# Reordering VectorE and TensorE work in the first stage of a four-stage sequence kernel

## What was changed

The same calls are made with the same operands; only their order in three lists is another. On VectorE `normalize(C * s - 1)` stands before `scan(C * s)` instead of behind it, and each `gating` stands before the part of `soft` that it followed. In the last step, `gating(C * s)` also stands before `turn_in(0)` of the next stage. On TensorE `x_turn(s, 0)` stands before the first half of `out_proj(C * s - 1)` instead of between its halves. The lists of ScalarE, GpSimd and the DMA queue are as they were.

```diff
@@ vector
             if s:
                 normalize(C * s - 2)
                 residual(C * s - 1)
+                normalize(C * s - 1)
             scan(C * s)
-            if s:
-                normalize(C * s - 1)
             weigh(C * s)
@@ vector
             output(C * s, 1)
+            gating(C * s)
             if s + 1 < NS:
                 soft(s + 1, 1)
             else:
                 following_stage["turn_in"](0)
-            gating(C * s)
             update(C * s + 1)
             output(C * s + 1, 0)
             output(C * s + 1, 1)
             low(C * s)
+            gating(C * s + 1)
             if s + 1 < NS:
                 soft(s + 1, 2)
-            gating(C * s + 1)
@@ tensor
             if s:
                 sum_sq(C * s - 2)
                 sum_sq(C * s - 1)
+            x_turn(s, 0)
             if s:
                 out_proj(C * s - 1, 0)
-            x_turn(s, 0)
-            if s:
                 out_proj(C * s - 1, 1)
             x_turn(s, 1)
```

## What the kernel has to compute

```python
zxbcdt = jnp.einsum('bld,di->bli', hidden_states, W_in)       # gate | x, B, C | dt
xBC = jax.nn.silu(conv(xBC))                                  # causal, 4 taps
dt = jax.nn.softplus(dt + dt_bias)
dA = jnp.exp(dt * -jnp.exp(A_log))
def step(h, inp):                                             # one token
    h = h * dA_t[:, :, None, None] + (dt_t[:, :, None] * x_t)[..., None] * B_t[:, None, None, :]
    y = jnp.einsum('bhpn,bn->bhp', h, C_t)
    return (h, y)
y = ys + D_skip * x
y = y * jax.nn.silu(gate)
y = y * jax.lax.rsqrt(jnp.mean(y * y, axis=-1) + EPS) * norm_w
out = jnp.einsum('bld,do->blo', y, W_out)                     # then residual and layer norm
```

## Baseline

| | before |
|---|---|
| time, median of 3 runs | 1197.96 us (1196.98 to 1201.34) |
| time of the profiled execution | 1197.96 us |
| its span in the profile | 1196.2 us |
| busy: TensorE / VectorE / ScalarE / GpSimd | 90% / 63% / 48% / 27% |
| busy from 200 to 270 us, inside the first stage: TensorE / VectorE / ScalarE | 67.87 / 67.20 / 47.99 us of 70 |
| one step of the first stage (start of the scans of `scan(C * s)` at 253.61, then at 304.94) | 51.33 us |

### Profiler output for the unedited kernel

The page is one execution under the profiler, slowest core; times in us unless marked ns, Lnnn a source line. Parts: engine busy times, 40 slices in busy tenths (PEclk is TensorE's granted clock), DMA queues, the critical chain, the costliest instruction groups (busy, mean ns, idle before and its releaser), DMA issues. The chain is left out here.

```text
span 1196.2 us, 18432 instructions
## 1 busy us (share of the span) xinstructions
PE 1080.9 (90%) x6912; PEld 946.9 (79%) x6912; DVE 755.5 (63%) x1303; ACT 574.5 (48%) x1189; POOL 327.0 (27%) x441
## 2 busy tenths in 40 slices
PE   6789999999999975998999999827999999999997
PEld 6778888888888854898888889726878878878876
DVE  6899999999999986467677666543433223223213
ACT  6866767666676743566546655512321321321320
POOL 1022304122131243723342334111321321321320
PEclk9899999999999987999999999967999999999989
DMA  5504122141312371301100110009003003002001
GB/s 186 191 11 129 47 93 103 37 138 43 98 51 71 121 249 43 150 1 36 36 27 10 36 36 19 18 18 373 5 10 97 1 1 106 0 0 70 1 1 53
DMA packets 41587, 81.17 MB, mean 68 GB/s; under 512 B 7456, under 2 KB 13472, under 8 KB 39456
## 3 DMA queue, kind: packets, MB, share of 16 engines
q1 hardware_dynamic: 41504, 80.06, 19.6%
HBM read 67.19 MB, written 12.85 MB: 67 GB/s over the span
## 5 line engine op out<-in xcount | busy, mean ns | idle before, releaser
L1703 ACT ACTIVATE d_sg<-d_psg,d_gs 128x512 f32<-128x512 f32 x64 | 44.1, 690 | 244.9 <-PE d_psg L1782 244.9
L1741 DVE SCALAR_TENSOR_TENSOR d_h<-d_psu,d_us,d_sg 128x512 f32<-128x512 f32 x64 | 48.1, 751 | 168.2 <-PE d_psu L1782 159.5
L1678 POOL TENSOR_TENSOR d_hl<-d_h,d_hh 128x512 fp32r<-128x512 f32 x64 | 82.7, 1293 | 167.2 <-ACT d_hh L1692 167.2
L604 DVE SCALAR_TENSOR_TENSOR a_xs<-a_xpre,a_cvec,a_xs 128x256 f32<-128x256 f32 x192 | 100.2, 537 | 7.0 <-ACT a_xs L477 2.5
L1794 PE MATMUL d_pso<-d_wd,d_hh 128*128 128x512 f32 x256 | 101.8, 398 | 2.9 <-POOL d_hl L1678 2.9
L1794 PE MATMUL d_pso<-d_wd,d_hl 128*128 128x512 f32 x256 | 101.3, 396 | 0.0
L353 POOL TENSOR_TENSOR a_sg<-a_sg 128x512 f32<-128x512 f32 x16 | 24.7, 1546 | 223.1 <-ACT a_sg L469 223.1
L687 DVE TENSOR_TENSOR_SCAN a_L<-a_L,a_ident 128x512 f32<-128x512 f32 x64 | 78.4, 1224 | 2.2
L826 PE MATMUL banks<-a_xth,a_wxh 128*128 128x256 f32 x256 | 76.1, 297 | 0.0
L826 PE MATMUL banks<-a_xth,a_wgh 128*128 128x256 f32 x256 | 75.0, 293 | 0.0
L826 PE MATMUL banks<-a_xtl,a_wxh 128*128 128x256 f32 x256 | 73.7, 288 | 0.0
(11 more groups left out here) (288 smaller groups left out, 3219.0 us busy)
## 6 DMA issues: line engine op xcount, KB each, us to landing
a_L<-decays SPq DMA_DIRECT2D x16, 1024.0 KB, 5.0
a_xf<-in_x SPq DMA_DIRECT2D x16, 256.0 KB, 3.4
a_xr<-in_x SPq DMA_DIRECT2D x16, 256.0 KB, 2.7
tokens<-a_xr SPq DMA_DIRECT2D x16, 256.0 KB, 2.7
c_xb<-tokens SPq DMA_DIRECT2D x16, 256.0 KB, 2.8
tokens<-c_xb SPq DMA_DIRECT2D x16, 256.0 KB, 2.0
d_xin<-tokens SPq DMA_DIRECT2D x16, 256.0 KB, 4.5
d_wd_codes<-in_down_w SPq DMA_DIRECT2D x4, 1024.0 KB, 15.7
```

The source lines that it names most:

```text
L604: ins = dve.scalar_tensor_tensor(out=dst, in0=src[:, k:k + T], scalar=vec[:, k:k + 1], in1=dst, op0=ALU.mult, op1=ALU.add)
L1678: pool.tensor_tensor(hl[:, m, :], h32[:, m % 2, :], hh[:, m, :].bitcast(F32), ALU.subtract).then_inc(s_hl, 1)
L1703: act.activation(sg[:, m % 2, :], ps_g[:, m % 2, :], ACT.Silu, scale=gs[:, m:m + 1]).then_inc(s_sg, 1)
L1741: dve.scalar_tensor_tensor(out=h32[:, m % 2, :], in0=ps_u[:, m % 2, :], scalar=us[:, m:m + 1], in1=sg[:, m % 2, :], op0=ALU.mult, op1=ALU. ...
```

## Timing with the edit

Run time went up by 1.4%.

The changed kernel took 1215.36 us (median of 4 runs, 1214.04 to 1218.13) against 1199.43 us before: a ratio of 1.0136, 95% interval 1.0114 to 1.0158, so 15.9 us slower. The profiled execution took 1211.35 us, with a span of 1209.6 us.

The account below looks back on a forecast made before the run. It took VectorE to bound the first stage, with TensorE's new waits mostly hidden. Seven steps of 2.25 us gave 15.8 us, cut to 15 us for unseen slack: 1213 us, range 1204 to 1220 us.

Parts of the forecast that it names:

- VectorE sets the step: First stage, eight steps: VectorE runs its list nearly without a gap, so new stalls enter the 51.33 us step almost in full.
- The wait of TensorE for the scanned decays: Scan output, first stage: TensorE waits 0.25 us for VectorE, read as a sign that VectorE sets the step.
- Normalize waits for GpSimd: VectorE, normalize directly after its statistics: about 1.35 us wait that the scans covered before; seven steps, 9.5 us.
- The first gating delays the Ln, the masking and the state update: First stage: gating (1.22 us) shifts the logarithm and masking by 1.15 us, stalling the update; 0.9 us a step, 6.3 us.
- The 0.2 us to spare at the later output: First stage, later output: about 0.2 us of slack, taken off the 1.15 us shift to leave 0.9 us a step.
- TensorE's waits are mostly hidden: TensorE waits about 1.2 us for softplus, 0.5 us more for SiLU; these 1.7 us lie beside VectorE's 2.25 us.
- The side on which the time might have stayed: Rival: TensorE sets the step, its filled 0.6 us Gram matrix wait pays for the rest, 1198 us; within half a per cent 7%.
- TensorE's half clock: Rival raised after measurement: TensorE sets the first-stage step and loses most of the time at half clock; no chance given.

## Afterwards

### Why the prediction was right, and where a step of it failed

The forecast was 1213 us, 15 us slower, in a range of 1204 to 1220 us; measured were 1215.36 us, 15.9 us slower. The main cause is the one it named: in the first stage VectorE goes through its list almost without a gap, so two new waits in that list, seven times each, pass into the time. They are the late `normalize`, which now asks GpSimd for its factor right after the statistics, and the state update, which now waits for ScalarE's masking. With the early `normalize` and the early first `gating` alone the kernel was 11.2 us slower (ratio 1.0093, interval 1.0070 to 1.0116), with VectorE idle 0.93 and 1.21 us a step at these two places, and a step of 53.55 us in place of 51.36 us.

- **VectorE sets the step: right.** Before the change it was busy 287.58 of 300 us between 100 and 400 us; of the rest only little is waiting for other engines, 2.1 us listed in the whole stage. The wait of TensorE for the scanned decays that the forecast took as a sign of this, 0.25 us, is listed in only one step of the stage. With `normalize` alone moved, TensorE began to wait up to 1.3 us at the scan output, five times, and the kernel was 6.1 us slower (1.0051, interval 1.0031 to 1.0071).
- **Normalize waits for GpSimd: right mechanism, term too large.** Predicted were 1.35 us a step, 9.5 us in seven; with this move alone VectorE was idle 0.93 us there, the step 1.13 us longer, and the kernel 6.1 us slower. The 1.35 us were taken from a `norm` (GpSimd's two operations) that ran beside the convolution on VectorE (0.38 and 0.80 us). With VectorE idle they took 0.19 and 0.55 us. Beside the scans, where the kernel before had them, they took 1.20 and 1.54 us, and nobody waited.
- **The first gating delays the Ln, the masking and the state update: right, term somewhat too small.** Predicted were 0.9 us a step and 6.3 us in all; with this move alone VectorE waited 1.21 us, and the kernel was 7.8 us slower (1.0065, interval 1.0048 to 1.0082). The step was 1.53 us longer on average, and 1.0 to 1.2 us longer (52.40 and 52.60 us) in the two steps that do not follow a fall of TensorE's clock. The 0.2 us to spare at the later output are there, a wait for TensorE of 0.18 us that is gone, but `low`, which makes the low parts of the gated result next, now waits 0.17 us for ScalarE.
- **TensorE's waits are mostly hidden: this step failed in part.** The forecast hid TensorE's two new waits, for the end of the softplus and for the SiLU ahead of the early transpose, beside VectorE's. The waits were close to those named (1.38 us for the softplus, forecast 1.2; 0.99 us ahead of the transpose, of which 0.4 us are new, forecast 0.5), and each move alone is nearly hidden: 2.0 us for the second `gating`, 0.7 us for the transpose, the latter within the noise. What was not foreseen is what the waits bring with them. The granted clock fell from 2.4 to 1.2 GHz for about 3 us in each of six steps. The output projection then ended too late for `residual`, which adds it up on VectorE, and VectorE waited 0.3 to 0.55 us each time, 2.8 us in all. With everything but the transpose the kernel was 11.5 us slower, with the transpose 16.3 us: in company it costs some 3 to 5 us (3.2 us by the steps, 7 x 0.45; 4.8 us by the ratios, give or take 3 us).
- **Not foreseen: the second gating meets GpSimd.** Beside GpSimd's sum of squares the multiplication took 2.31 us in place of 1.22. Most of this was paid before as well, by the small operations of the softplus, so that with this move alone the step grew by 0.3 to 0.5 us where no fall of the clock came before it. Added to the early `normalize` and the early first `gating`, it lengthened the step by 0.46 us (53.55 to 54.01 us). The Trainium skill, page SBUF — State Buffer, section Who interferes with whom, says that a VectorE instruction with two inputs in SBUF contends with a GpSimd instruction that reads SBUF. The trace agrees: this multiplication has two SBUF inputs and took 2.31 us with GpSimd's additions running, 1.22 us without.

So the total was right partly by luck. Against the moves made alone, `normalize` was put 3.4 us too high, the first `gating` 1.5 us too low, and the 2.7 us of the other two moves were taken as hidden. Against the trace of the whole change, the step was put too low: 2.25 us longer by forecast, 3.10 us in the trace. Over seven steps that would be 21.7 us, and only 15.9 us reached the time; in the profiled execution, 13.4 us slower than the one before, some 2.3 us came back in the last step of the first stage and 2.3 us in the fourth stage. The side on which the time might have stayed, TensorE setting the step with its 0.6 us wait for the Gram copy filled, did not come about, since the early transpose has to wait 0.99 us for a SiLU that stands behind that same copy in ScalarE's list.

TensorE's half clock was the strongest rival as the cause of the whole loss. It is not: where the two waits of VectorE were alone, the steps after a fall of the clock (53.43 to 53.60 us) were no longer than the others (53.42 and 53.80 us). It does count where `normalize` stands in its old place: with the transpose alone a step after a fall took 52.6 us in place of 51.4 us, and in just these steps VectorE waited 1.0 us for ScalarE's high parts of the next input, which come from a transpose on TensorE. With the first `gating` alone the steps after a fall took 52.9 to 53.2 us in place of 52.4 and 52.6 us, with the same wait. With the early `normalize`, whose wait comes ahead of this point in VectorE's list, that wait is gone. And it counts where the early transpose and the waits come together. In all these cases the low clock reaches the step as a wait in VectorE's list. Why the clock fell in one step and not in the next of the same kernel was not settled. The Trainium skill, page TensorE: Matmul & The Clock Gate, section Part 1: The HAM clock gate, states just two levels, 1.2 GHz for an array that was idle and 2.4 GHz for a busy one; the granted clock in the trace after shows the two, 0.50 and 1.00, but the array was busy again and had been idle only about 1 us shortly before. In the kernel before it fell once, after an idle time of 0.56 us that other steps had as well. The two `gating` moves without the early `normalize` were not tried.

### What to carry to other kernels

Find the engine whose list has no waits; on it, never put an operation directly behind the one that starts a round trip through another engine (statistics, then GpSimd's power, then normalize), and put first what another engine needs to answer you later (here the 0.17 us that feed the Ln, ahead of the 1.22 us of gating). Work that is "ready early" is not worth doing early if its result is not what anyone waits for. A delay on another engine, a lower clock too, costs nothing until it reaches that list: look for the instruction there that begins to wait. For the price of such a wait take the other engine's duration in the state it will have then: beside scans, beside taps and beside an idle VectorE the same two operations took 2.7, 1.2 and 0.7 us.

### What the runs showed of the hardware

- GpSimd's two operations on 128x1 took 0.19 and 0.55 us with VectorE idle, 0.38 and 0.80 us beside its three-operand taps, 1.20 and 1.54 us beside its scans with two SBUF inputs. The slowdown also goes the other way: 2.31 us in place of 1.22 us for a 128x1024 multiplication, 1.28 us in place of 0.19 us for a `scalar_tensor_tensor` on 128x32.
- The granted clock of a TensorE that was busy 97% of the time from 100 to 420 us before the change, and 94% after it, still fell to half for about 3 us: once before, within 2 us of an idle time of 0.56 us, and six times after, as TensorE came back from an idle time of 0.99 us. Products of 128x512 then came 0.43 us apart in place of 0.23 us.
- One fall of the clock cost from nothing to 1.3 us of a step: 1.3 us with VectorE waiting up to 1.0 us for the chain behind TensorE, nothing where VectorE's wait for GpSimd, ahead of that point in its list, had already made it later (with the early `normalize` and the early first `gating`, steps of 53.43 to 53.60 us after a fall, 53.42 and 53.80 us without).
